# First four items of a routed FFN kernel in another order, two more items transposed by DMA

## The chip, the cores and the metric

One core of one Trainium2 chip. The metric is device microseconds of one execution; the kernel before has a median of 192.15 us over three runs (191.94, 192.15, 193.96).

## The reference, cut to what matters

```python
def _L0_xattn_ref(hidden, token_ids, Wg, Wu, Wd):      # Wg = Wu = Wd = ctx (4 x 512 x 512)
    expert_ids = min(clip(token_ids, 0, 24999) // 6250, 3)
    for e in range(4):
        g = silu(einsum('bsd,fd->bsf', hidden, Wg[e]))
        u = einsum('bsd,fd->bsf', hidden, Wu[e])
        y = einsum('bsf,df->bsd', g * u, Wd[e])
        out = where(expert_ids == e, y, out)
def _L0_ffn_ref(x, weight, bias):                       # 512 x 512
    alpha = mean(abs(weight))  # of each output row
    bw = where(weight >= 0, 1, -1) * alpha
    return x @ bw.T + bias
x = x + _L0_xattn_ref(layernorm(x), tokens, ctx, ctx, ctx)
x = x + _L0_ffn_ref(layernorm(x), L0_ffn_weight, L0_ffn_bias)
```

x is 2048 tokens by 512, float32. Each token goes through one of four experts, chosen by its token id.

## The kernel before

**Routing.** Tokens are sorted by expert with one-hot matmuls, and their rows of x are gathered in that order by indirect DMAs on POOL (`gather`) into the 16 tiles of 128 rows in `xs`. An "item" is one (expert, tile) pair; there are 19, since a tile in which the expert changes is done once for each. A mask folded into `item_scale` zeroes the rows of other experts. DVE makes the tables of this (`rows_in_item`, `scale_items`).

**Weights.** Each expert's 1 MB of float32 is split into two float16 parts, so that matmuls run on 16-bit data. ACT squares it (`square`, L394), PE sums the squares down the columns (`column_norms`, L934), DVE takes the largest and makes power-of-two scales of it (`scale_weights`, L559). ACT then writes the high part in two halves (`prep_hi`, L399) and DVE the rest (`prep_lo`, L551). This happens once for each of the experts 0 to 3, between the first items; with the data of this case items 0 to 3 need experts 0 to 3 to be ready at the latest (their code waits for expert i before item i).

**An item.** Statistics (`stats1`, DVE), two instructions on one column each on POOL for 1/sqrt(var) (`constants1`), the normalised rows `h` (`normalise`, DVE), transposed on PE (`transpose1`) into `ps_hT`, split into high (`make_hT_hi`, ACT) and rest (`rest_h`, DVE). `product1` is 12 matmuls of 512 columns: high by high, rest by high, and high by `ct_lo`, the last in two halves of which each waits for its `prep_lo` when the item is below 4. Then silu (ACT), `gate` (DVE), `transpose_g` (PE), a second split, `product2` (12 matmuls), and `residual` (DVE), which adds into `xs`. `residual(j)` overwrites rows which a later item of the same tile may still need, so it waits until `h` of item j+3 has been written (semaphore `s_h`).

From item 7 (`FIRST_BY_DMA`) `h` is not transposed on PE: ACT centres it (`norm1`), ACT and DVE write it as two float16 parts (`make_part1_hi`, `make_part1_lo`), and a DMA transpose from SP's queue (`transpose_parts1`) puts both parts into `hT`. The second layer does the same for each tile (`norm2`, `make_part_hi`, `make_part_lo`, `transpose_parts2`) and multiplies by the signs of the weight (`product3_parts`, 8 matmuls); its scale `alpha` comes from row sums on ACT (`sum_weights`), which SP writes to DRAM and reads back broadcast (L258, L260) ahead of all transposes in its queue.

**Order.** There is no scheduler: every engine runs its list of calls in the order written by hand, and semaphores order the engines. Items 0 to 2 have such a list each; from item 3 on a `body(i)` on each engine handles item i, the next items' preparation and tile i-5 or i-6 of the second layer. Instructions behind a waiting one on the same engine wait too. On SP the wait stands in the queue of DMAs.

## Time and profile before

| | |
|---|---|
| median of three runs | 192.15 us |
| the profiled execution, and its span | 191.35 us, 189.6 us |
| PE busy | 160.9 us (85%), 775 instructions |
| DVE busy | 137.2 us (72%) |
| POOL busy | 107.5 us (57%) |
| ACT busy | 88.5 us (47%) |
| granted TensorE clock, mean | 0.978 |
| share of the chain that ended last: POOL, issue, DVE, ACT, DMA | 21%, 20%, 10%, 8%, 8% |

The span goes from the first to the last instruction; the time around it is 1.75 us. "Busy" doesn't say what bounds a stage: PE is busy for nearly all of the time from 80 us on, and idle in places before 60 us. A granted clock of 1.0 is 2.4 GHz, 0.5 is 1.2 GHz.

### The profile page before, as it was taken

The numbers are of one execution on the slowest core, as the hardware profiler recorded it, in microseconds if no ns is written. First come the engines' busy times: TensorE is split into PE (matmuls) and PEld (weight loads), VectorE is DVE, ScalarE is ACT, GpSimd is POOL, SyncE is SP. The second block draws the span as 40 slices with busy tenths as digits, with TensorE's granted clock in tenths as the row PEclk, the third lists the DMA queues.
The fourth block names the chain that finished last, engine by engine and source line by source line (L and its number), as shares of the span: only waits on it lengthen the run. The fifth ranks groups of instructions, "written<-read, shape, count | busy, mean of one in ns | idle before, by whom it ended". The sixth has DMA issues, their size and how long they took to land.

```text
span 189.6 us, 2894 instructions
## 1 busy us (share of the span) xinstructions
PE 160.9 (85%) x775; PEld 79.8 (42%) x775; DVE 137.2 (72%) x295; ACT 88.5 (47%) x129; POOL 107.5 (57%) x148
## 2 busy tenths in 40 slices
PE   5697866649449998799999999999999999997870
PEld 1443332424225453355454554444444445544550
DVE  4888785960796598877886785967869679758780
ACT  5461744351453537635646456554654643454110
POOL 4273407372501124677866868669686687482862
PEclk9999999687999999999999999999999999999998
DMA  5769992534120002573453824537245562533412
GB/s 140 304 162 343 374 377 83 160 85 137 27 84 0 6 0 49 121 160 64 111 98 92 147 55 111 110 95 129 57 111 111 108 118 55 126 95 59 105 61 111
DMA packets 35214, 22.47 MB, mean 119 GB/s; under 512 B 29824, under 2 KB 29824, under 8 KB 35200
## 3 DMA queue, kind: packets, MB, share of 16 engines
q1 hardware_dynamic: 32640, 13.91, 32.2%
q0 software_dynamic: 2560, 8.39, 13.2%
q8 instruction: 7, 0.11, 0.3%
q14 instruction: 7, 0.06, 0.1%
HBM read 11.02 MB, written 4.20 MB: 80 GB/s over the span
## 4 chain that ended last, share of the span: by engine, by line
POOL 21%; issue 20%; DVE 10%; ACT 8%; DMA 8%; PE 5%; DVEq 4%; ACTq 1%; POOLq 1%; SPq 0%
POOL out_rows L348 9%; POOL out_rows_dram L353 7%; DMA alpha_dram<-row_abs 5%; ACT raw L450 4%; POOL rs L324 4%; DVEq L241 3%; DMA raw<-raw 3%; DVE raw L747 2%; PE ps_y L923 2%; DVE xs L726 1%; POOL var L321 1%; DVE bn L732 1%; PE ps_m L1001 1%; ACT silu L423 1%; PE ps_y L930 1%
## 5 line engine op out<-in xcount | busy, mean ns | idle before, releaser
L321 POOL TENSOR_SCALAR var<-mv 128x1 f32<-128x1 f32 x35 | 10.7, 307 | 44.4 <-DVE mv L700 29.1
L348 POOL TENSOR_TENSOR out_rows<-xs,scaled 128x512 f32<-128x512 f32 x14 | 22.4, 1602 | 16.8 <-issue 14.5
L1001 PE MATMUL ps_m<-raw 128*128 128x512 f16 x112 | 26.5, 379 | 1.0 <-DMA raw<-raw 1.0
L763 DVE SCALAR_TENSOR_TENSOR gu<-ps_z,item_scale,silu 128x512 f32<-128x512 f32 x18 | 13.5, 749 | 16.4 <-issue 8.3
L747 DVE SCALAR_TENSOR_TENSOR raw<-h,rs,raw 128x512 f16<-128x512 f32 x15 | 13.6, 906 | 15.3 <-ACT raw L450 15.3
L923 PE MATMUL ps_z<-ct_hi,hT 128*128 x72 | 19.4, 394 | 4.2 <-ACT ct_hi L403 3.9
L455 ACT ACTIVATE h<-xs,mv 128x512 f32<-128x512 f32 x16 | 11.5, 722 | 23.9 <-DVE mv L734 20.7
L324 POOL TENSOR_TENSOR rs<-var,minus_half 128x1 f32<-128x1 f32 x35 | 20.4, 584 | 2.9
L313 POOL DMA_INDIRECT xs<-in_x,token_of x16 | 16.3, 1018 | 9.3 <-DVE token_of L643 5.3
L442 ACT ACTIVATE gT_hi<-ps_gT 128x512 f16<-128x512 f32 x18 | 10.7, 597 | 20.5 <-PE ps_gT L909 20.2
L923 PE MATMUL ps_z<-ct_lo,hT 128*128 x72 | 18.6, 379 | 1.1 <-DVE ct_lo L555 1.1
L930 PE MATMUL ps_y<-ct_hi,gT_lo 128*128 x72 | 19.4, 393 | 0.0
L930 PE MATMUL ps_z<-ct_hi,hT 128*128 x72 | 18.9, 387 | 0.0
L339 POOL TENSOR_TENSOR xs<-xs,bias_bc 128x512 f32<-128x512 f32 x15 | 18.9, 1262 | 0.0
L923 PE MATMUL ps_y<-ct_hi,gT_hi 128*128 x72 | 18.5, 379 | 0.0
L923 PE MATMUL ps_y<-ct_lo,gT_hi 128*128 x72 | 18.5, 379 | 0.0
L353 POOL DMA_INDIRECT out_rows_dram<-out_rows,token_of x14 | 14.7, 1048 | 4.0 <-POOL out_rows L348 4.0
L1001 PEld LDWEIGHTS ps_m<-raw 128*128 128x128 f16 x112 | 10.9, 98 | 14.0 <-issue 1.4
L423 ACT ACTIVATE silu<-ps_z,item_scale 128x512 f32<-128x512 f32 x18 | 12.1, 671 | 9.4 <-issue 5.6
L450 ACT ACTIVATE raw<-h,rs 128x512 f16<-128x512 f32 x15 | 10.8, 722 | 11.2 <-POOL rs L324 11.2
L909 PE MATMUL ps_gT<-ident,gu 128*128 128x128 f32 x76 | 12.1, 283 | 3.2 <-DVE gu L763 3.0
L726 DVE SCALAR_TENSOR_TENSOR xs<-ps_y,item_scale,xs 128x512 f32 (+1 forms) x18 | 13.4, 746 | 1.9 <-PE ps_y L930 1.5
(166 smaller groups left out, 267.6 us busy)
## 6 DMA issues: line engine op xcount, KB each, us to landing
raw<-in_ctx_t SPq DMA_DIRECT2D x4, 1024.0 KB, 6.6
w_raw<-in_weight SPq DMA_DIRECT2D x1, 1024.0 KB, 12.8
wt_raw<-in_weight_t SPq DMA_DIRECT2D x1, 1024.0 KB, 14.3
xs<-in_x,token_of POOLq DMA_INDIRECT x16, 3.6
bias_bc<-in_bias SPq DMA_DIRECT2D x1, 256.0 KB, 14.2
alpha<-alpha_dram SPq DMA_DIRECT2D x1, 256.0 KB, 4.4
raw<-raw SPq DMA_TRANSPOSE x15, 3.1
out_rows_dram<-out_rows,token_of POOLq DMA_INDIRECT x14, 2.8
```

Source lines behind the costliest of these rows:

```text
L313: pool.indirect_dma_start(out=xs[:, j * D:(j + 1) * D], out_offset=None, in_=x, in_offset=bass.IndirectOffsetOnAxis(ap=token_of[:, j:j + 1 ...
L324: g.tensor_tensor(rs[:, j:j + 1], var[:, j:j + 1], minus_half[:], ALU.pow).then_inc(s_rs, 1)
L339: g.tensor_tensor(tile_of(xs, j), tile_of(xs, j), bias_bc[:], ALU.add).then_inc(s_xb, 1)
L348: g.tensor_tensor(out_rows[half][:], tile_of(xs, j), scaled[:], ALU.add).then_inc(s_out, 1)
L353: pool.indirect_dma_start(out=out, out_offset=bass.IndirectOffsetOnAxis(ap=places, axis=0), in_=rows, in_offset=None).then_inc(s_scattered ...
L423: a.activation(silu[:], z_bank(i)[:], ACT.Silu, scale=item_col(0, i)).then_inc(s_silu, 1)
L450: a.activation(parts[j % 2][:, 0:D], h2[:], ACT.Identity, scale=rs2[:, j:j + 1]).then_inc(s_part_hi, 1)
L726: v.scalar_tensor_tensor(tile_of(xs, tile), ps[:], item_col(2, j), tile_of(xs, tile), ALU.mult, ALU.add).then_inc(s_x1, 1)
L747: v.scalar_tensor_tensor(parts[j % 2][:, D:], h2[:], rs2[:, j:j + 1], parts[j % 2][:, 0:D], ALU.mult, ALU.subtract).then_inc(s_part_lo, 1)
L923: last = t.matmul(ps[:, cols], hi[:, k * P:(k + 1) * P], block, start=(start and k == 0), stop=(stop and k == KD - 1))
L930: last = t.matmul(ps[:, cols], lo[:, k * P:(k + 1) * P], block, start=False, stop=(stop and k == KD - 1))
L1001: last = t.matmul(ps[:], block, half_sign16[:, k], start=(part == 0 and k == 0), stop=(part == 1 and k == KD - 1))
```

## The change

Four edits of the order of the first items and one of a boundary:

1. `FIRST_BY_DMA` goes from 7 to 5: items 5 and 6 are centred on ACT and transposed by DMA. SP's queue holds their transposes, so the write and the read of alpha are placed between them (write ahead of the transposes of body 4, read ahead of those of body 5).
2. For items 0 to 4, `normalise` leaves DVE: ACT centres the rows into a new tile `centred` and POOL multiplies by `rs1` into `h`. The mask of these items gets the sign that centring turns.
3. `scale_items` (two or three small multiplications for each expert) goes from DVE to POOL.
4. POOL's gathers: three ahead of item 0, then one each between its other work, then two per body where there were four.
5. `squares` has two buffers, `column_norms` and `square` are placed elsewhere, and the filling matmuls (`warm`) are 6, 4 and 10 where they were 0, 9 and 9.

```diff
-FIRST_BY_DMA = 7
+FIRST_BY_DMA = 5
...
-        squares, ones_r = sb("squares", [P, KD * D], f32r), sb("ones_r", [P, P], f32r)
+        squares, ones_r = sb("squares", [P, 2, KD * D], f32r), sb("ones_r", [P, P], f32r)
...
-            for i in range(LAG, LAG + BY_DMA):
+            for i in range(FIRST_BY_DMA - 2, LAG + BY_DMA):
+                if i == LAG - 1:
+                    write_alpha()
+                if i == LAG:
+                    read_alpha()
...
+            def normalise(j):
+
+                pool.wait_ge(s_rs1, j + 1)
+                pool.wait_ge(s_centred, j + 1)
+                at_least(pool, s_hT_ps, j)
+                g.tensor_scalar(h[:], centred[:], rs1[:, j:j + 1], None, ALU.mult).then_inc(s_h, 1)
+
+            def scale_items(w):
+
+                if w == 0:
+                    pool.wait_ge(s_route, R["signed_of_expert"])
+                pool.wait_ge(s_scale, w + 1)
+                value = scale_bits[:, w].bitcast(f32)
+                signed = signed_of_expert[:, w].unsqueeze(1).broadcast_to([P, 2, NIP])
+                into = item_scale if w == 0 else scale_of_item
+                signal = s_item_scale if w == 0 else s_of_item
+                g.tensor_tensor(into[:, w, 0:2], signed,
+                                value[:, Z_SCALE:G_SCALE + 1].unsqueeze(2).broadcast_to([P, 2, NIP]), ALU.mult)\
+                 .then_inc(signal, 1)
+                g.tensor_tensor(into[:, w, 2:3], of_expert[:, w:w + 1],
+                                value[:, Y_SCALE:].unsqueeze(2).broadcast_to([P, 1, NIP]), ALU.mult)\
+                 .then_inc(signal, 1)
+                if w > 0:
+                    pool.wait_ge(s_of_item, 2 * w)
+                    g.tensor_tensor(item_scale[:, w], item_scale[:, w - 1], scale_of_item[:, w], ALU.add)\
+                     .then_inc(s_item_scale, 2)
+
...
                     in_=rows, in_offset=None).then_inc(s_scattered[half], 16)
             pool.wait_ge(s_token_of, 1)
-            for j in range(4):
+            for j in range(3):
                 gather(j)
             constants1(0)
+            normalise(0)
+            gather(3)
+            scale_items(0)
+            constants1(1)
+            normalise(1)
+            scale_items(1)
             gather(4)
-            constants1(1)
             gather(5)
             def body(i, half):
                 if has(i + 2, NI):
                     constants1(i + 2)
+                if i + 2 < FIRST_BY_DMA:
+                    normalise(i + 2)
+                if i + 2 < E:
+                    scale_items(i + 2)
                 if has(i - LAG - 1, NT):
                     finish(i - LAG - 1, half)
-                for j in range(6 + i * 4, min(NT, 10 + i * 4)):
+                for j in range(6 + i * 2, min(NT, 8 + i * 2)):
                     gather(j)
                 if has(i - LAG + 1, NT):
                     constants2(i - LAG + 1)
...
-                at_least(act, s_norm_ps, w)
-                a.activation(squares[:], raw[:, w].rearrange("p a d -> p (a d)"), ACT.Square).then_inc(s_squares, 1)
+                at_least(act, s_norm_ps, w - 1)
+                a.activation(squares[:, w % 2], raw[:, w].rearrange("p a d -> p (a d)"), ACT.Square).then_inc(s_squares, 1)
...
                              scale=scale_bits[:, w, W_SCALE:W_SCALE + 1].bitcast(f32)).then_inc(s_prep_hi, 1)
             def norm1(j):
+                tile = load(act, item_tile, j, NT - 1) if j > 0 else 0
+                act.wait_ge(s_stats1, j + 1)
                 if j < FIRST_BY_DMA:
+                    at_least(act, s_h, j)
+                    a.activation(centred[:], tile_of(xs, tile), ACT.Identity, bias=mv1[:, j, 0:1], scale=-1.0)\
+                     .then_inc(s_centred, 1)
                     return
-                tile = load(act, item_tile, j, NT - 1)
-                act.wait_ge(s_stats1, j + 1)
                 if j <= FIRST_BY_DMA:
                     at_least(act, s_hT_ps, j)
                 else:
...
             square(0)
             square(1)
             prep_hi(0, 0)
+            norm1(0)
             prep_hi(0, 1)
+            prep_hi(1, 0)
             make_hT_hi(0)
-            prep_hi(1, 0)
+            act.wait_ge(s_item_tile, 1)
+            norm1(1)
             prep_hi(1, 1)
             make_hT_hi(1)
+            make_silu(0)
             square(2)
-            make_silu(0)
             make_gT_hi(0, gT_hi)
+            norm1(2)
+            make_silu(1)
             prep_hi(2, 0)
-            make_silu(1)
             prep_hi(2, 1)
             make_hT_hi(2)
             make_gT_hi(1, gT_hi)
+            norm1(3)
             square(3)
             make_silu(2)
             prep_hi(3, 0)
             make_hT_hi(3)
+            norm1(4)
+            prep_hi(3, 1)
             make_gT_hi(2, gT_hi)
-            prep_hi(3, 1)
             sum_weights(0)
             for i in range(3, LAST_ITEM):
                 body(i)
...
-                tile_2 = load(dve, item_tile, i + 2, NT - 1) if i + 2 < FIRST_BY_DMA else None
-                if i + 2 < FIRST_BY_DMA:
-                    normalise(i + 2, tile_2)
...
             scale_weights(0)
             stats1(0, 0)
+            scale_weights(1)
             rows_in_item()
-            scale_items(0)
-            tile_1 = load(dve, item_tile, 1, NT - 1)
-            scale_weights(1)
-            stats1(1, tile_1)
-            normalise(0, 0)
+            stats1(1, load(dve, item_tile, 1, NT - 1))
+            rest_h(0)
             prep_lo(0, 0)
-            rest_h(0)
             prep_lo(0, 1)
-            normalise(1, tile_1)
-            scale_items(1)
+            tile_2, tile_3 = (load(dve, item_tile, j, NT - 1) for j in (2, 3))
             rest_h(1)
+            gate(0)
             prep_lo(1, 0)
-            gate(0)
             prep_lo(1, 1)
-            tile_2 = load(dve, item_tile, 2, NT - 1)
             stats1(2, tile_2)
+            scale_weights(2)
             rest_g(0)
-            scale_weights(2)
             gate(1)
-            normalise(2, tile_2)
-            scale_items(2)
             prep_lo(2, 0)
-            tile_3 = load(dve, item_tile, 3, NT - 1)
-            stats1(3, tile_3)
             rest_h(2)
             prep_lo(2, 1)
+            stats1(3, tile_3)
             rest_g(1)
-            normalise(3, tile_3)
+            tile_1, tile_4 = (load(dve, item_tile, j, NT - 1) for j in (1, 4))
             residual(0, 0)
-            tile_1, tile_4 = (load(dve, item_tile, j, NT - 1) for j in (1, 4))
             gate(2)
+            scale_weights(3)
             stats1(4, tile_4)
-            scale_weights(3)
-            scale_items(3)
             rest_h(3)
             prep_lo(3, 0)
             rest_g(2)
-            normalise(4, tile_4)
             residual(1, tile_1)
             prep_lo(3, 1)
-            tile_5 = load(dve, item_tile, 5, NT - 1)
-            stats1(5, tile_5)
+            stats1(5, load(dve, item_tile, 5, NT - 1))
             for i in range(3, LAST_ITEM):
                 body(i)
             tile_17, tile_18 = (load(dve, item_tile, j, NT - 1) for j in (LAST_ITEM - 1, LAST_ITEM))
...
             last.then_inc(s_slot_ps, 1)
             pe.wait_ge(s_ident, 1)
             pe.wait_ge(s_ones_r, 1)
+            warm(6)
             column_norms(0)
-            warm(9)
+            warm(4)
             column_norms(1)
-            warm(9)
+            warm(10)
             pe.wait_ge(s_token_of, 1)
             pe.wait_ge(s_item_expert, 1)
             load_expert(0)
             load_expert(1)
             transpose1(0)
             warm(2)
-            product1(0, expert[0], between=lambda: transpose1(1))
+            product1(0, expert[0])
+            transpose1(1)
+            product1(1, expert[1], between=lambda: transpose_g(0))
             column_norms(2)
-            product1(1, expert[1], between=lambda: transpose_g(0))
             load_expert(2)
             product2(0, expert[0], between=lambda: transpose1(2))
             transpose_g(1)
-            column_norms(3)
             product1(2, expert[2])
             load_expert(3)
             product2(1, expert[1], between=lambda: transpose1(3))
+            column_norms(3)
             transpose_g(2)
             for i in range(3, LAST_ITEM):
                 body(i)
```

## Rows read from the trace of the kernel before

**Rows 1.** Busy time of each engine by stretch: length, busy us (instructions), clock, DMA, GB/s

```profile
40.00:60.00 20.00, 14.33 (x63) 7.13 (x64) 10.47 (x22) 7.06 (x12) 6.32 (x9) 0.91 0.27 79
80.00:100.00 20.00, 20.00 (x100) 9.89 (x99) 15.97 (x28) 9.94 (x15) 14.51 (x17) 1.00 0.49 106
```

**Rows 2.** PE by time: start, us, line, tiles, count, idle before and its releaser

```profile
8.81 2.04 PE L939 MATMUL ps_half<-squares,ones_r 128*128 128x512 f32 x4 [1.14 <-ACT squares L397]
10.66 3.81 PE L893 MATMUL ps_warm<-warm_src 128*128 128x512 f16 x9
...
34.77 1.12 PE L909 MATMUL ps_hT<-ident,h 128*128 128x128 f32 x4 [3.35 <-DVE h L717]
...
40.77 1.57 PE L939 MATMUL ps_half<-squares,ones_r 128*128 128x512 f32 x4 [2.48 <-ACT squares L397]
...
53.53 1.03 PE L923 MATMUL ps_z<-ct_hi,hT 128*128 x4 [3.85 <-ACT ct_hi L403]
...
56.92 0.59 PE L923 MATMUL ps_z<-ct_lo,hT 128*128 x2 [1.06 <-DVE ct_lo L555]
57.35 0.60 PE L909 MATMUL ps_hT<-ident,h 128*128 128x128 f32 x4
```

**Rows 3.** Busy time by stretch as rows 1, before and after the second fall of the clock

```profile
37.98:41.39 3.41, 0.93 (x6) 0.59 (x5) 2.92 (x4) 2.40 (x2) 2.68 (x3) 1.00 0.19 48
41.39:44.80 3.41, 3.41 (x10) 1.24 (x9) 0.00 (x0) 0.00 (x0) 1.91 (x2) 0.50 0.69 196
```

**Rows 4.** The chain that ended last, in order of time: start, us, what

```profile
63.00 9.32 DMA alpha_dram<-row_abs
72.34 0.34 SPq L260
72.79 5.08 DMA raw<-raw
...
78.01 1.89 PE ps_m L1001 x8
```

**Rows 5.** DVE by time, columns as rows 2

```profile
13.26 0.21 DVE L676 TENSOR_TENSOR row_at_least<-item_row,first 128x80 f32<-128x80 f32 x1
...
14.47 0.28 DVE L690 TENSOR_TENSOR signed_of_expert<-of_expert,signed_in 128x80 f32<-128x80 f32 x1
...
30.10 0.68 DVE L564 TENSOR_REDUCE norm<-ps_half 128x1 f32<-128x512 f32 x1
...
31.50 0.17 DVE L575 TENSOR_SCALAR scale_bits<-exponent 128x4 int32<-128x4 int32 x1
...
34.18 0.54 DVE L717 TENSOR_SCALAR h<-xs,mv,rs 128x512 f32 x1
...
35.16 1.28 DVE L555 SCALAR_TENSOR_TENSOR ct_lo<-raw,scale_bits,ct_hi 128x1024 f16<-128x1024 f32 x1
36.35 0.68 DVE L698 BATCH_NORM_STATS2 bn<-xs 128x6 f32 x1
...
37.17 0.66 DVE L704 TENSOR_TENSOR hT<-ps_hT,hT 128x512 f16<-128x512 f32 x1
```

**Rows 6.** ACT by time, columns as rows 2

```profile
50.10 1.15 ACT L403 ACTIVATE ct_hi<-raw,scale_bits 128x1024 f16<-128x1024 f32 x1 [3.10 <-DVE scale_bits L575]
...
72.53 0.72 ACT L415 ACTIVATE h<-xs,mv 128x512 f32 x1
```

**Rows 7.** POOL by time, columns as rows 2

```profile
18.67 1.49 POOL L324 TENSOR_TENSOR rs<-var,minus_half 128x1 f32<-128x1 f32 x1
...
29.21 0.57 POOL L324 TENSOR_TENSOR rs<-var,minus_half 128x1 f32<-128x1 f32 x1
...
38.36 1.53 POOL L313 DMA_INDIRECT xs<-in_x,token_of  x1 [0.19 <-issue]
40.20 0.96 POOL L313 DMA_INDIRECT xs<-in_x,token_of  x1 [0.30 <-issue]
...
70.81 1.27 POOL L339 TENSOR_TENSOR xs<-xs,bias_bc 128x512 f32<-128x512 f32 x1
```

More of the change, by code:

```diff
@@ L255, in _, with write_alpha, read_alpha @@
             sp.dma_start(bias_bc[:], bias.partition_broadcast(P)).then_inc(s_bias, 16)
[L256 to L260 removed]
+            def write_alpha():
+                sp.wait_ge(s_row_abs, KD)
+                with nc.allow_non_contiguous_dma(reason="2 KB, once"):
+                    sp.dma_start(alpha_dram.rearrange("(b p) -> p b", p=P), row_abs[:]).then_inc(s_alpha_dram, 16)
+            def read_alpha():
+                sp.wait_ge(s_alpha_dram, 16)
+                sp.dma_start(alpha2[:], alpha_dram.partition_broadcast(P)).then_inc(s_alpha, 16)
             def transpose_parts1(j):
@@ L938, in column_norms @@
                 for k in range(KD):
-                    last = t.matmul(ps_half[:], ones_r[:], squares[:, k * D:(k + 1) * D], start=(k == 0),
+                    last = t.matmul(ps_half[:], ones_r[:], squares[:, w % 2, k * D:(k + 1) * D], start=(k == 0),
                                     stop=(k == KD - 1))
```

32 lines of the change are left out of this document (3 added, 29 removed).

## The prediction

> **What bounds the kernel now.** I read the busy time by stretch first. From 80 to 100 us PE is busy for 20.00 of 20.00 us at the full clock, so nothing done elsewhere can shorten that part. From 40 to 60 us it is busy for 14.33 of 20 and its mean clock is 0.91 [rows 1]. The time to be won lies before 60 us. PE's list by time says where: it waits 3.35 us for `h` of item 2, 2.48 us for the squares of expert 3, 3.85 us for the second half of that expert's `ct_hi`, and 1.06 us for `ct_lo` [rows 2]. All four are preparation of weights or rows that comes late; none is a matmul too many. After the idle stretch from 37.98 to 41.39 us, in which PE did 0.93 us of work, the granted clock is 0.50, that is 1.2 GHz, until 44.80 us [rows 3]. A fall like it follows the wait of 3.35 us. The last part of the start is a chain through SP: alpha's write takes 9.32 us to land, its read and the first transpose of the second layer are issued behind it, the transpose takes 5.08 us, and PE starts `product3` at 78.01 us [rows 4]. From there on PE is the bound, so **the gain is the amount by which that `product3` starts earlier.** I follow the lists of the engines up to it.
>
> **Durations.** A split, gate or residual of 512 columns on DVE or ACT follows the one before it by 0.6 to 0.7 us, `stats1` takes 0.82, half a `prep_lo` 1.19 to 1.28, `scale_weights` 30.10 to 31.67 = 1.57, the row tables 13.26 to 14.75 = 1.5 [rows 5]; half a `prep_hi` 1.15, centring 0.72 [rows 6]; two matmuls of 512 columns 0.43 at full clock [rows 2], so a product is 2.6 us and a transpose 0.45. `constants1` has 0.57 for its power and 0.2 to 0.3 around it, a gather 0.96 plus 0.30 [rows 7].
>
> **The unknown price: multiplying 128x512 by a column on POOL.** No row has it. DVE did the whole normalisation in 0.54 us [rows 5], and I take that as the lower end. POOL's nearest row is the addition of two 128x512 tiles, 1.27 us [rows 7]; I take this value, as it is the same engine and size. Upper end: the same engine beside a busy DVE, where a power took 1.49 us instead of 0.57 and a gather 1.53 instead of 0.96 [rows 7], that is about 1.6 to 2.6 times, so 2 to 3 us.
> The Trainium skill (GPSIMD Engine Reference, "Performance versus the Vector engine") gives about 0.77 us for a best-case loop over 512 elements and says that one input goes faster than two. By that estimate the two multiplications that stand in the path below would each be 0.5 us cheaper and the forecast 1 us lower. No row shows it.
>
> **Edit 5, the start.** Six filling matmuls at 0.42 us [rows 2] now stand ahead of the first `column_norms`. It started at 8.81 after 1.14 us of idleness; it now starts 7.7 + 2.5 = 10.2 and ends between 11.4 and 12.1, depending on the clock: 0.9 us later. The second one no longer waits for the first one's buffer, and comes after 4 fillers instead of 9. DVE's list becomes the limit: scales of expert 0 at 13.4, `stats1(0)` 14.3, scales of expert 1 16.0 (with a wait for its norm), tables 17.5, `stats1(1)` with a register load 18.6, `rest_h(0)` 19.3, two `prep_lo` 21.8. `product1(0)` ends at 22.3. Item 0's multiplication on POOL (15.3 to 16.5) is ready before DVE is and costs nothing.
>
> **Edits 2 and 3, items 1 and 2.** From 22.3: transpose of item 1 to 22.7, `make_hT_hi` 23.4, `rest_h` 24.1, `gate(0)` 24.8, two `prep_lo` 27.2. `product1(1)` ends at 27.7, `column_norms(2)` at 28.9, and DVE has the scales of expert 2 at 30.5; before it was 31.67 [rows 5], 1.2 us later. DVE has lost three normalisations (3 x 0.54) and two `scale_items` to get there. Then `rest_g`, `gate(1)`, ACT's two `prep_hi` to 32.7 and `make_hT_hi(2)` to 33.2, `rest_h(2)` 33.9, `prep_lo` 35.1, `stats1(3)` 35.9. `product1(2)` ends at 35.9. PE has no wait like the 3.35 us of before, since `h` of item 2 is made on POOL by 30.2, beside other work.
>
> **A new wait at item 3.** `product2(1)` needs `residual(0)`, and that needs `h` of item 3, now the end of a chain over three engines: `stats1(3)` 35.9, `constants1` 36.8, multiplication 38.1, `residual(0)` 38.9. PE idles for 3.0 us. `product2(1)` with a transpose in it ends at 41.9, `column_norms(3)` at 43.1 (the squares were made on ACT during the wait, so the 2.48 us are gone), scales of expert 3 at 44.75. Half of `prep_hi(3)` began with these scales at 50.10 before [rows 6], so this is 5.3 us earlier.
>
> **The second new wait.** ACT now has `prep_hi(3,0)`, a split, `norm1(4)` and `prep_hi(3,1)`: 1.05 + 0.5 + 0.65 + 1.15, to 48.1, and `product1(3)` starts 48.1 against 53.53. On POOL, `scale_items(3)` waits for the scales, and queued behind it are two gathers and then `constants1(4)` with its multiplication: 44.75 + 0.8 + 2.6 + 0.85 + 1.3 = 50.3. `residual(1)` waits for that on DVE and the last `prep_lo(3,1)` is behind `residual(1)`: 51.0, 52.3. `product1(3)` ends at 52.8; before it was 57.35 [rows 2]. **4.5 us earlier.**
> The clock takes something back. PE idles for 3.0 us at 36 and for 4.6 us from 43.5. In the rows such idleness was followed by 3.4 us at 1.2 GHz [rows 3]. After the second one it would hit the first 8 matmuls of `product1(3)` (1.7 becomes 3.4 us, to 51.5) while the last four wait until 52.3 anyway, so I charge 0.4 us.
>
> **Edit 1, items 5 and 6.** PE loses two transposes (0.9 us), DVE two splits and two normalisations but gains two `make_part1_lo`, ACT gets four instructions for two. SP issues the transpose of item 5 at about 56; it lands some 3 us later than that and PE asks for it after 61. So it is hidden. Bodies 3 and 4 on DVE run 53.4 to 66.6 without a rest and `gate(5)` is ready for PE at 67.8. That is ahead of what SP allows: ACT's last row sum comes 4.6 us earlier with the rest, at 58.4; alpha lands 58.4 + 9.32 = 67.7; read and transpose: 68.1 + 5.08 [rows 4]; `product3(0)` at 73.3 against 78.01. **4.7 us**, less the 0.4 of the clock. The 0.9 us that PE saved is spent waiting there. Write and read of alpha keep the wait they had, and the transpose of item 6, issued between them, is not needed before 68.
>
> **Edit 4.** Four gathers instead of six are out before 20 us; the later ones still land 10 us or more before their `stats1`, except that they stand in POOL's list as counted above. Price elsewhere: nothing.
>
> **Sum.** 4.3 us off the profiled execution of 191.35 (span 189.6 and 1.75 around it) gives 187.05. The median of before is 192.15, 0.8 above it: 192.15 - 4.3 = 187.85; I say 187.8.
>
> **Rivals.**
> - *More is won (0.19).* If the POOL multiplication costs what DVE paid (0.54), both new waits shrink by 0.7 us each; and if the fillers let PE reach the full clock before its first `column_norms`, another 0.7 goes. Gain 6.4, time 185.7. Against it: alpha's landing would have to move as well, which it does only as far as `product1(3)` does.
> - *The clock falls at the first new wait too (0.10).* `product2(1)` and `column_norms(3)`, 4.2 us of PE work in the path, would run 3.4 us at half speed: 1.7 us. Time 189.5. For it: 0.93 us of work in 3.41 was followed by the fall [rows 3]. Against: before and after this wait PE is busy without a break.
> - *Alpha lands late (0.10).* Its write took 9.32 us with little else moving; it now runs beside four gathers and two transposes. Each us more shows in full at `product3(0)`. With 3 us more, 190.8.
> - *DVE holds POOL up, and it is slower (0.07).* The mechanism is the stretching seen at 18.67 and 38.36 [rows 7]. If all POOL work in the path were stretched so, items 1 and 2 lose 0.7 us each, item 3 0.9 + 1.3, and item 4 0.9 + 1.3 + 2 x 0.57: 6.9 us in all, and 194.7. It decides against the change from 4.3 us on. Against it: at items 3 and 4 DVE stands waiting for just this POOL work, so little runs beside it. The Trainium skill (SBUF — State Buffer, "SBUF: two separate sides", on the port pair that VectorE and GpSimd share) says that the pair is held for a whole instruction and the loser fully blocks. The two stretched rows agree with that; the case of this rival is that the rule strikes on the path.
>
> The forecast has the remaining 0.54. The bounds of the multiplication alone give 186.4 to 190. **Range 184.6 to 190.9**: it leaves out the slower rival, the worst of alpha, and the best of the first rival. A measurement here tells about 1% from no change, that is 1.9 us. Faster by more: the forecast, the first rival, and part of the clock's (0.80); within 1%: mostly the alpha and clock rivals (0.12); slower 0.08.
>
> **What would show it.** PE: `product1(2)` ends near 36, a wait of about 3 us for `residual(0)` (for `xs`, no longer for squares), `product1(3)` starts near 48 and not 53.5. DVE: an idle stretch ahead of `residual(0)` and `residual(1)` ended by POOL's `h`. POOL: the multiplication near 1.3 us. SP: alpha's write some 4.6 us earlier and still 9 us long, and PE waiting for it ahead of the first `product3`, more than the 1 us of before. Wrong would be a POOL multiplication over 2 us, a clock of 0.5 from 39 on, or an alpha that lands after 70. Stages after 80 us should be the same, only shifted.

## The result and the profile after

The changed kernel takes 198.64 us in the median (195.76 to 201.17) where the kernel before, on the same chip, takes 192.05 (190.02 to 194.17): a ratio of 1.031, 95% interval 1.024 to 1.038. The forecast was 187.8. The profiled execution of the changed kernel took 199.07 us, with a span of 196.9; it is one of its slower ones, and the ratio is taken over the others, so the 7.3 us between the two spans are more than the 3.1%, which are 5.9 us.

First the busy time by stretch, on the columns of [rows 1] (length, then busy us and instructions of PE, PEld, DVE, ACT and POOL, then PE's clock, the DMA share and GB/s), in the kernel after:

```profile
40.00:60.00 20.00, 12.55 (x48) 6.29 (x49) 9.58 (x17) 7.42 (x13) 9.76 (x13) 0.83 0.18 52
```

Before, this stretch had 14.33 us of PE at a clock of 0.91 [rows 1]. It was to be the one that gets fuller; it got emptier and slower. PE's list by time shows where (start, us, line, tiles, count, idle before it and its releaser):

```profile
36.48 1.03 PE L936 MATMUL ps_z<-ct_lo,hT 128*128 x4
...
40.89 1.62 PE L936 MATMUL ps_y<-ct_hi,gT_hi 128*128 x4 [3.38 <-DVE xs L754]
...
51.81 1.88 PE L936 MATMUL ps_z<-ct_hi,hT 128*128 x4 [4.69 <-ACT ct_hi L448]
...
57.48 0.59 PE L936 MATMUL ps_z<-ct_lo,hT 128*128 x2 [1.87 <-DVE ct_lo L609]
...
73.96 0.66 PE L922 MATMUL ps_gT<-ident,gu 128*128 128x128 f32 x4 [1.63 <-DVE gu L791]
...
79.84 1.88 PE L936 MATMUL ps_z<-ct_hi,hT 128*128 x4 [5.22 <-DMA hT<-raw]
81.52 1.91 PE L936 MATMUL ps_z<-ct_lo,hT 128*128 x4
83.23 1.91 PE L943 MATMUL ps_z<-ct_hi,hT 128*128 x4
84.93 2.19 PE L1014 MATMUL ps_m<-raw 128*128 128x512 f16 x8
```

Two things are to be seen. `product1(3)` starts at 51.81, only 1.7 us earlier than the 53.53 of [rows 2], and its last two matmuls, held 1.87 us by `ct_lo`, end at 57.9, 0.6 us later than before. So **the start gained nothing** in this execution. In the profiles of e1 and e3 below, with the same order up to this point, it gained 1.0 us: there the clock didn't fall behind the wait of 3.4 us, and `product1(3)` ends at 56.4 and 56.3. Then, ahead of `product1(6)` at 79.84, there is a wait of 5.22 us for a transpose by DMA, which had no counterpart before, and the twelve matmuls behind it take 5.1 us instead of 2.6. `product3(0)` starts at 84.93 against 78.01 [rows 4]: **6.9 us lost between 74 and 85**. After it the two traces run side by side, 7.3 us apart.

SP's queue after, in the same columns, and then the chain that ended last (start, us, what):

```profile
61.72 1.35 SPq L273 DMA_TRANSPOSE hT<-raw  x1
63.56 0.38 SPq L261 DMA_DIRECT2D alpha_dram<-row_abs  x1
67.47 1.24 SPq L273 DMA_TRANSPOSE hT<-raw  x1
76.67 0.34 SPq L265 DMA_DIRECT2D alpha<-alpha_dram  x1
```

```profile
66.66 0.76 DVE raw L767
...
67.47 12.24 DMA hT<-raw
...
79.84 3.59 PE ps_z L936 x8
```

The transpose of item 6 is issued at 67.47, as soon as DVE has its parts, while alpha's write is in flight since 63.56, and it takes 12.24 us; the one of item 5 before it took 3.8. The write itself takes 13.1 us instead of 9.32 [rows 4]. POOL issued the gathers of tiles 14 and 15 at 65.49 and 66.80, also behind the write, and they take 12.0 and 12.4 us. The write ends at 76.7, the gathers at 77.5 and 79.2, the transpose at 79.7. What the DMA engines do in the meantime, and the clock after it, by stretch (the DMA share is the time of all packets over that of the 16 engines, and can pass 1):

```profile
66.00:72.00 6.00, 6.00 (x32) 2.92 (x30) 5.25 (x11) 3.30 (x6) 3.99 (x6) 1.00 1.03 57
72.00:75.00 3.00, 0.99 (x6) 0.42 (x4) 1.17 (x2) 0.56 (x1) 1.02 (x2) 1.00 0.33 14
75.00:78.00 3.00, 0.00 (x0) 0.00 (x0) 0.00 (x0) 0.00 (x0) 0.00 (x0) 0.55 0.67 110
78.00:81.00 3.00, 1.16 (x3) 0.50 (x4) 0.51 (x1) 1.21 (x2) 0.00 (x0) 0.50 1.17 174
81.00:84.00 3.00, 3.00 (x8) 1.03 (x7) 2.93 (x6) 0.93 (x2) 0.98 (x3) 0.50 0.59 117
```

From 66 to 72 us the DMA share is 1.03 and yet only 57 GB/s move; from 78 to 81, with the write landed, 1.17 of share move 174. The engines count as busy with packets that hardly advance, and most of that time is the gathers' packets: from 67 to 80 us they have 62.6% of the 16 engines' time, for 0.52 MB. After the wait the granted clock is 0.50 until 84, that is 1.2 GHz.

POOL's list shows the unknown price of the prediction:

```profile
14.90 1.58 POOL L348 TENSOR_SCALAR h<-centred,rs 128x512 f32<-128x512 f32 x1 [0.22 <-ACT centred L456]
20.00 3.28 POOL L348 TENSOR_SCALAR h<-centred,rs 128x512 f32<-128x512 f32 x1
...
38.39 1.58 POOL L348 TENSOR_SCALAR h<-centred,rs 128x512 f32<-128x512 f32 x1
48.34 0.25 POOL L359 TENSOR_TENSOR scale_of_item<-signed_of_expert,scale_bits 128x40 f32<-128x40 f32 x1 [8.38 <-DVE scale_bits L629]
49.59 1.06 POOL L322 DMA_INDIRECT xs<-in_x,token_of  x1 [0.37 <-issue]
50.95 1.71 POOL L322 DMA_INDIRECT xs<-in_x,token_of  x1 [0.30 <-issue]
53.68 1.58 POOL L348 TENSOR_SCALAR h<-centred,rs 128x512 f32<-128x512 f32 x1
```

The multiplication is 1.58 us for items 0, 2, 3 and 4, and 3.28 for item 1, whose start is beside two `prep_lo` halves on DVE (19.44 to 21.91 us). Item 4's stands behind two gathers and ends at 55.3, where 50.3 was forecast.

### The profile page after: what moved, and what is told of

It is laid out like the page before. It is cut to its first block, busy times and chain, and to the rows that moved or that the text cites. A ratio compares the mean times of both kernels' runs of the same rounds, so it can differ in the third digit from the quotient of the medians.

```text
span 196.9 us, 2908 instructions
## 1 busy us (share of the span) xinstructions
PE 162.7 (83%) x769; PEld 79.2 (40%) x769; DVE 133.0 (68%) x277; ACT 93.6 (48%) x136; POOL 121.9 (62%) x164
## 4 chain that ended last, share of the span: by engine, by line
POOL 26%; issue 17%; DVE 17%; PE 15%; ACT 9%; DMA 7%; DVEq 5%; ACTq 1%; POOLq 1%; SPq 0%
POOL out_rows L384 9%; POOL out_rows_dram L389 6%; DMA hT<-raw 6%; ACT raw L498 5%; POOL rs L333 4%; DVEq L242 4%; PE ps_y L936 3%; POOL h L348 3%; PE ps_z L936 3%; DVE ct_lo L609 3%; DVE raw L775 2%; DVE xs L754 2%; PE ps_half L952 2%; POOL xs L322 1%; POOL var L330 1%
## 5 line engine op out<-in xcount | busy, mean ns | idle before, releaser
L936 PE MATMUL ps_z<-ct_hi,hT 128*128 x72 | 20.2, 406 | 11.1 <-DMA hT<-raw 5.2
L322 POOL DMA_INDIRECT xs<-in_x,token_of x16 | 19.5, 1221 | 9.5 <-DVE token_of L679 5.2
L775 DVE SCALAR_TENSOR_TENSOR raw<-h,rs,raw 128x512 f16<-128x512 f32 x15 | 13.6, 904 | 15.6 <-ACT raw L498 15.6
L936 PE MATMUL ps_z<-ct_lo,hT 128*128 x72 | 19.7, 393 | 2.7 <-DVE ct_lo L609 2.7
L936 PE MATMUL ps_y<-ct_hi,gT_hi 128*128 x72 | 19.1, 389 | 3.4 <-DVE xs L754 3.4
L333 POOL TENSOR_TENSOR rs<-var,minus_half 128x1 f32<-128x1 f32 x35 | 19.6, 561 | 2.9
L943 PE MATMUL ps_z<-ct_hi,hT 128*128 x72 | 20.0, 404 | 0.6 <-DVE hT L740 0.6
L936 PE MATMUL ps_y<-ct_lo,gT_hi 128*128 x72 | 19.4, 393 | 0.0
L943 PE MATMUL ps_y<-ct_hi,gT_lo 128*128 x72 | 18.5, 379 | 0.0
L490 ACT ACTIVATE gT_hi<-ps_gT 128x512 f16<-128x512 f32 x18 | 10.7, 594 | 12.8 <-PE ps_gT L922 12.5
L767 DVE SCALAR_TENSOR_TENSOR raw<-h,rs,raw 128x512 f16<-128x512 f32 x14 | 11.4, 812 | 7.4 <-ACT raw L479 7.4
L498 ACT ACTIVATE raw<-h,rs 128x512 f16<-128x512 f32 x15 | 10.8, 722 | 11.5 <-POOL rs L333 11.5
L479 ACT ACTIVATE raw<-h,rs 128x512 f16<-128x512 f32 x14 | 10.1, 722 | 12.3 <-DMA hT<-raw 7.2
```

Source lines behind the costliest of these rows:

```text
L322: pool.indirect_dma_start(out=xs[:, j * D:(j + 1) * D], out_offset=None, in_=x, in_offset=bass.IndirectOffsetOnAxis(ap=token_of[:, j:j + 1 ...
L333: g.tensor_tensor(rs[:, j:j + 1], var[:, j:j + 1], minus_half[:], ALU.pow).then_inc(s_rs, 1)
L498: a.activation(parts[j % 2][:, 0:D], h2[:], ACT.Identity, scale=rs2[:, j:j + 1]).then_inc(s_part_hi, 1)
L775: v.scalar_tensor_tensor(parts[j % 2][:, D:], h2[:], rs2[:, j:j + 1], parts[j % 2][:, 0:D], ALU.mult, ALU.subtract).then_inc(s_part_lo, 1)
L936: last = t.matmul(ps[:, cols], hi[:, k * P:(k + 1) * P], block, start=(start and k == 0), stop=(stop and k == KD - 1))
L943: last = t.matmul(ps[:, cols], lo[:, k * P:(k + 1) * P], block, start=False, stop=(stop and k == KD - 1))
```

## The experiments

**Theory A**: the loss is a collision. Alpha's write, in flight, holds up whatever other DMA is issued behind it, on any queue, until it lands. Edit 1 put the transpose of item 6 there, where PE soon needs it; edit 4 put gathers there, which lengthen the write. **Rival B**: SP's own queue is the cause, a transpose behind a write in one queue. **Rival C**: the new start (edits 2, 3 and 5) costs the time, and the transpose is late because its parts are. Ratios are to the kernel before, beside which each ran, with 95% intervals.

**e1, another queue.**

```diff
-                if i == LAG - 1:
-                    write_alpha()
+                    # ACT, body 3, behind sum_weights(1)
+                    a.dma_start(alpha_dram.rearrange("(b p) -> p b", p=P), row_abs[:]).then_inc(s_alpha_dram, 16)
```

> The changed kernel with alpha's write (2 KB in 4-byte pieces) issued from ACT's queue instead of SP's. In the trace after the change the transpose of item 6, issued on SP at 67.47, lands 12.24 us later (3.0 is usual), and alpha's write, issued at 63.56, lands 13.1 us later. Theory A: the 4-byte writes to DRAM hold up the DMA engines themselves, for every queue. Then the transpose of item 6 still takes 8 to 12 us, PE still waits some 5 us for it, and the time stays near 198. Theory B (rival): the transpose only stands behind the write in SP's own queue. Then it lands in 3 to 4 us, the wait of 5.2 us and the stretch at the lower clock after it (2.6 us) go, and the time is about 191.

1.0299 (1.0222 to 1.0375), no better. DMA issues from 58 to 70 us (median us to landing at the end of the line):

```profile
xs<-in_x,token_of POOLq DMA_INDIRECT x4, 7.6
hT<-raw SPq DMA_TRANSPOSE x2, 7.8
alpha_dram<-row_abs ACTq DMA_DIRECT2D x1, 2.0 KB, 12.3
```

The transpose of item 6, issued on SP's queue at 65.78, takes 11.8 us behind a write on ACT's (the 7.8 is the middle of both transposes), and PE waits 4.8 us. Rival B falls.

**e2, the write earlier.**

```diff
+            write_alpha()      # SP, ahead of its loop
+            read_alpha()
...
+            act.wait_ge(s_gu, 3)
+            sum_weights(0)
+            sum_weights(1)     # ACT, ahead of prep_hi(3, 0)
```

> The changed kernel with the row sums for alpha moved ahead of prep_hi(3, 0) on ACT, where ACT idles 7.7 us for the scales of expert 3, and write and read of alpha ahead of all transposes on SP. By both theories alpha's write is over before the transpose of item 6 is issued: that transpose lands in 3 to 4 us, PE does not wait for it, the clock does not fall behind it. 6.9 us of the 7.3 that the changed kernel's span is longer stand there, so about 191 to 192. If instead the transposes of items 5 and 6 are slow for another reason (too many transposes close together), the wait stays and the time is near 198. Theory A adds: gathers that are in flight during alpha's write, some 44 to 54 us, take much longer than their 3.5 us to land.

1.0027 (0.9990 to 1.0065). The write is issued at 45.22, lands 10.3 us later, and the transpose of item 6 takes 6.1. No PE wait for a DMA. The two gathers issued while the write was in flight, at 50.36 and 51.72, took 7.0 and 6.4 us, where the same two take 3.5 to 4.2 in the kernel after, without a write beside them: as theory A asks. The 3% go when write and transpose are apart, the new start being untouched: rival C can't explain the loss. But nothing is won either, so the start is worth about zero.

**e3, the orders without edit 1; e4, edit 1 without the orders.**

```diff
-FIRST_BY_DMA = 5
+FIRST_BY_DMA = 7               # e3, in the kernel after
...
-FIRST_BY_DMA = 7
+FIRST_BY_DMA = 5               # e4, in the kernel before, with the SP order of after
```

> The changed kernel with FIRST_BY_DMA = 7 and alpha's write and read ahead of all transposes, as before: the order edits alone. If the collision with alpha's write is the loss, this is at 190 to 193, within 1% of before: in the trace after the change z of item 3 ended 0.6 us later than before, so the order edits alone gain nothing or little. If the order edits themselves (POOL's 1.58 to 3.28 us multiplications, clock falls) are the loss, it is at 195 or more.

> The kernel before with FIRST_BY_DMA = 5 and SP's queue in the changed kernel's order: the DMA edit alone. Theory of the collision: alpha's write is issued near 63 as before, the transpose of item 6 some us behind it lands late by 5 us or more, PE waits and falls to the lower clock: 195 to 199. If the loss needs the order edits, it stays at 190 to 192.

1.0052 (1.0005 to 1.0099) and 1.0002 (0.9958 to 1.0047). Each half costs next to nothing; together they cost 3.1%. The issues of e4 say why. SP's queue by time:

```profile
64.99 0.38 SPq L260 DMA_DIRECT2D alpha_dram<-row_abs  x1
69.17 2.10 SPq L272 DMA_TRANSPOSE hT<-raw  x1
73.78 0.34 SPq L264 DMA_DIRECT2D alpha<-alpha_dram  x1
```

Here the transpose is behind the write too, and lands 4.8 us after its issue, at 73.97, with the write (8.8 us, 73.8). No gather is near, so the write keeps its 9 us, and the transpose is just in time. The collision was there in e4, for nothing. In e3 the write (from 61.95) takes 9.2 us with four gathers issued around it, at 60.54, 61.91, 66.59 and 67.95, and they take 10.0, 9.4, 6.2 and 6.2 us: the first, issued ahead of the write, is held too. No transpose stands behind it that PE needs before its landing. So two gathers behind the write didn't lengthen it here, where no transpose was in flight.

**e5, the gathers out earlier: four to a body.**

```diff
-                for j in range(6 + i * 2, min(NT, 8 + i * 2)):
+                for j in range(6 + i * 4, min(NT, 10 + i * 4)):
```

> The changed kernel with four gathers per body as before (6 to 9 behind scale_items(2), 10 to 13 behind scale_items(3), 14 and 15 in body 2), so that fewer are in flight with alpha's write. The DMA edit alone (e4) gave 1.0002 of before, though its transpose of item 6 also stood behind alpha's write and landed only with it; no gathers were near it there. If three things must meet (alpha's 4-byte writes, gathers behind them, the transpose), the write here lands in about 9 us instead of 13 and the transpose of item 6 with it; PE asks for it at about 76 (later than 74, since two more gathers stand ahead of item 4's constants on POOL and cost up to 2.5 us), so no wait or under 1 us: 193 to 195. If the write alone decides, the transpose still takes 9 to 12 us and PE waits 3 us or more: 197 to 200.

1.0484 (1.0390 to 1.0578), and the expected size was far off. The write is back to 8.8 us and the wait for the transpose of item 6 is gone, though `product3(0)` now waits 2.41 us for its own; but four gathers now stand on POOL ahead of each `constants1`. PE's list:

```profile
43.49 1.86 PE L936 MATMUL ps_y<-ct_hi,gT_hi 128*128 x4 [5.87 <-DVE xs L754]
...
63.54 1.01 PE L936 MATMUL ps_z<-ct_lo,hT 128*128 x2 [4.15 <-DVE ct_lo L609]
```

`residual(0)` is waited for 2.5 us longer and `product1(3)` ends at 64.3 instead of 57.9. A gather ahead of item 3's or item 4's constants delays PE; this measures edit 4's place in POOL's list, which the prediction had counted, from the bad side.

**e6, alpha without a DMA.** ACT scales the identity by `row_abs` into four blocks, PE sums their columns with ones ahead of body 5, ACT copies the sum to `alpha2`.

```diff
+            def spread_alpha():
+                pe.wait_ge(s_norm, E)
+                pe.wait_ge(s_diag, KD)
+                for b in range(KD):
+                    last = t.matmul(ps_half[:, b * P:(b + 1) * P], ones[:], diag[:, b], start=True, stop=True)
```

> The changed kernel without the two DMAs of alpha: ACT writes four diagonal 128x128 matrices of the row sums, PE multiplies them by ones into ps_half (ahead of body 5), ACT copies that to alpha2. Everything else, gathers too, stays. Theory A: the transpose of item 6 lands in 3 to 6 us, no PE wait for it, and no fall of the clock at 77 us. The first product3 no longer waits for alpha's read either. 7 us less than the changed kernel, plus some 0.5 for the added matmuls: 191 to 192. Rival: the gathers and transposes alone collide; then the wait remains at 3 us or more, 195.

0.9988 (0.9940 to 1.0036). No PE wait for a DMA, and the added matmuls take 0.9 us of PE (68.18 to 69.08).

**e9, the gathers out of the write's way by another road:** 6 to 10 after item 3's multiplication, where POOL waits 8.38 us for the scales of expert 3, 11 and 12 in body 2, 13 to 15 in body 3.

```diff
+            IDLE_GATHERS = {1: (6, 11), 2: (11, 13), 3: (13, 16)}
...
-                for j in range(6 + i * 2, min(NT, 8 + i * 2)):
-                    gather(j)
```

> The changed kernel with only POOL's gathers in other places: 6 to 10 behind item 3's multiplication and ahead of scale_items(3), where POOL idles 8 us for the scales of expert 3, 11 and 12 in body 2 and 13 to 15 in body 3. Alpha's write stays in SP's queue ahead of the transpose of item 6. Theory of three that must meet: no gather is issued behind the write, so the write lands in about 9 us, the transpose of item 6 with it, and PE waits under 2 us for it instead of 5.2. Besides, constants1(4) no longer stands behind two gathers: residual(1) comes up to 3 us earlier. Together 190 to 192. If write and transpose alone make the loss, the transpose lands 9 to 12 us after its issue and PE waits 4 us or more: 196 to 198.

1.0017 (0.9967 to 1.0067). The transpose of item 6, issued at 66.25 behind a write of 10.7 us (from 60.45), lands after 5.1 us, with the write again, and PE doesn't wait for it. What the DMA engines did, by share in 40 equal slices, first in e9 from 66 to 72 us (0.15 us each) with the transpose's time to landing, then in the kernel before from 63 to 72 (0.225 each), with the write's:

```profile
DMA  0000000002999999997000000000000000000000
hT<-raw SPq DMA_TRANSPOSE x1, 5.1
...
DMA  0020630000000000000000000000000000000000
alpha_dram<-row_abs SPq DMA_DIRECT2D x1, 2.0 KB, 9.3
```

The packets of the transpose are over by 68.9, and the engines then stand idle; yet it counts as landed only at 71.35, 0.2 us after the write, which lands at 71.15. In e4 and e5 too the packets are over 1.7 us or more before the landing, and that comes 0.2 us after the write's. **With no gather behind the write, it is the landing that waits, with the transpose's packets long over.** The write is alike: in the kernel before its packets are over by 65 us, and it lands at 72.3. e9 is no clean price of the gathers behind the write, since the start moves too: `product1(3)` ends at 54.8, but `gate(5)` is waited for 2.31 us, and the clock falls behind that.

**e13, the same 2 KB in fewer pieces.** Each partition writes its four numbers as one piece of 16 bytes: 128 pieces instead of 512. The layout in DRAM is then another and nothing undoes that, so each column of the output gets the scale of another one: this kernel times the write and doesn't compute the reference. All instructions and the other transfers are those of the kernel after.

```diff
-                sp.dma_start(alpha_dram.rearrange("(b p) -> p b", p=P), row_abs[:]).then_inc(s_alpha_dram, 16)
+                sp.dma_start(alpha_dram.rearrange("(p b) -> p b", p=P), row_abs[:]).then_inc(s_alpha_dram, 16)
```

> The changed kernel with alpha written as one 16-byte piece from each partition (128 pieces instead of 512 of 4 bytes). The layout in DRAM is then another, so the output's scale for each column is permuted; nothing else is left out. If the number of small pieces makes the write slow, it lands in 3 to 5 us, the transpose of item 6 in 4 to 6, and the time is 191 to 193. If it is the end of any such small write to DRAM (with gathers and a transpose behind it), it stays at 9 us or more and the time at 196 or more.

1.0000 (0.9951 to 1.0049). DMA issues from 58 to 70 us:

```profile
alpha<-alpha_dram SPq DMA_DIRECT2D x1, 256.0 KB, 5.4
xs<-in_x,token_of POOLq DMA_INDIRECT x5, 3.7
hT<-raw SPq DMA_TRANSPOSE x2, 4.7
alpha_dram<-row_abs SPq DMA_DIRECT2D x1, 2.0 KB, 1.9
```

The order of work is that of the kernel after, gathers and transposes in their places, and the write takes 1.9 us instead of 13.1. Gathers and transposes have medians of 3.7 and 4.7 us, where this view of the kernel after has 8.0 and 8.0; the transpose of item 6 itself takes 5.9 instead of 12.2. **It is this write, and its small pieces, that hold the others up**, not the number of transfers. The 3.1% are all there. Fewer pieces, larger pieces and another order in DRAM came together in this edit; which of them counts isn't shown.

**e14, only the two gathers behind the write moved**, from body 4 to body 6.

```diff
-                for j in range(6 + i * 2, min(NT, 8 + i * 2)):
+                for j in range(6 + i * 2, 8 + i * 2) if i < 4 else range(14, NT) if i == 6 else ():
```

> The changed kernel with only the two gathers that were issued behind alpha's write (of tiles 14 and 15, at 65.5 and 66.8) moved to body 6. Everything up to alpha's write is as in the changed kernel, the slow start too. Three that must meet: write lands in 9 to 10 us, the transpose of item 6 with it, some 73, before PE asks at 74.4: no wait, 191 to 193. If write and transpose suffice: 196 or more.

1.0176 (1.0081 to 1.0272), where 191 to 193 us were expected and 195.63 measured. The write lands 9.6 us after 64.16, not 13.1, and the wait of 5.22 us at `product1(6)` is gone; so these gathers do lengthen write and wait, here where transposes are in flight too. But PE's list shows a wait that was not forecast, one step on:

```profile
79.97 1.89 PE L1014 MATMUL ps_m<-raw 128*128 128x512 f16 x8 [2.22 <-DMA raw<-raw]
```

`product3(0)` needs alpha's read and its own transpose, which come behind the write as before [rows 4]. It starts 5 us earlier than in the kernel after, and 2 us later than before. Of the 3.1%, this run takes back 1.3, by two ratios whose intervals just overlap; the traces carry the reading.

**The start: e7, e8, e10.** All without the collision. e7 is e2 with idle matmuls in the two waits; e8 is e2 with DVE instead of POOL multiplying for items 3 and 4; e10 is e8 with the gathers of e9.

```diff
+            warm(8)            # e7, ahead of product2(1)
+            warm(14)           # e7, ahead of product1(3)
...
+            normalise(3)       # e8 and e10, on DVE, ahead of residual(0)
+            normalise(4)       # ahead of residual(1)
```

> e2 (row sums and alpha early) with filling matmuls in PE's two idle stretches: 8 ahead of product2(1), 14 ahead of product1(3) (1.7 and 3.0 us, in waits of 3.4 and 4.7). If the clock falls cost time in the order edits, product2(1) to column_norms(3) runs 1.5 us shorter, and the kernel is 1.5 to 2 us faster than e2: 190 to 190.5. If the clock costs nothing there (POOL and DVE set the pace), it is at e2's 192.

> e2 with the multiplications of items 3 and 4 on DVE instead of POOL (same place in the path, 0.54 for 1.58 us). In the path residual(0) waited for item 3's and residual(1), with prep_lo(3, 1) behind it, for item 4's. If my sum failed by POOL's price, this gives back about 1.0 us at each: 190 to 190.5. If DVE's own list or the clock sets the pace, it is at 192.

> e8 (alpha early, multiplications of items 3 and 4 on DVE) with the gathers placed as in e9. If the two gathers ahead of constants1(4) were a term of the path as I had them (2.6 us in the sum, 1.02 + 1.81 + 0.6 in e8), product1(3) ends 1.5 to 2 us earlier than in e8 (54.0 there), and the kernel gains 1 to 2 us on e8's ratio 0.9925: 0.982 to 0.987. If DVE's list or the later wait for gate(5) (2.3 us in e8) sets the pace, it stays at 0.992.

| run | median us | ratio to before | interval |
|---|---|---|---|
| e2 | 192.07 | 1.0027 | 0.9990 to 1.0065 |
| e7 | 191.25 | 0.9937 | 0.9898 to 0.9977 |
| e8 | 190.62 | 0.9925 | 0.9868 to 0.9981 |
| e10 | 190.48 | 0.9905 | 0.9847 to 0.9962 |

In e2 the granted clock was 0.66 from 52 to 57 us; in e7 it is 1.00 from 51 to 56, `product1(3)` starts at 51.01 instead of 52.64, waits 3.33 us for `ct_lo`, and ends 1.6 us earlier. The clock falls behind that wait instead (0.70 from 56 to 60), and `product3(0)` starts at 77.77 against 77.72 in e2. So the traces don't show where the 0.9 points between the two ratios, of different comparisons, come from. In e8 the wait for `residual(0)` is 2.46 instead of 3.38 us and `product1(3)` ends at 54.0, 4.7 us earlier than in e2 (1.0 of it was there at the start of `product1(2)`, ahead of what e8 changes, and the clock didn't fall behind the first wait). It doesn't keep that: at item 5 PE waits 2.33 us for `gate(5)` instead of 1.48, the clock is 0.57 from 72 to 76 us behind it, and `product3(0)` starts 1.2 us earlier than in e2 (76.52). That DVE is late there because it has two multiplications more is likely and not shown. e10 adds nothing that can be measured to e8.

**All cures together: e11, e12, e15.** e11 is e10's order with alpha made by PE and both groups of idle matmuls. e12 is e11 without edit 1. e15 is e11 with two buffers, and two semaphores, for the parts of `h`.

```diff
-FIRST_BY_DMA = 5
+FIRST_BY_DMA = 7               # e12, DVE normalises items 5 and 6
...
-        parts1 = raw[:, 1, 2].bitcast(f16)
+        parts1s = [raw[:, 1, n].bitcast(f16) for n in (2, 3)]   # e15
```

> Everything that helped together: e10's order, alpha spread by PE and no DMA of alpha (its four matmul groups in the wait for the scales of expert 3), fillers of 8 and 10 in the two idle stretches. Sum: e8 0.9925, gathers 1 to 2 us, clock at product2(1) and product1(3) 1 us, no wait for alpha's read: 0.975 to 0.982 of before, 187 to 188.5. If bodies 3 to 5 are bound by DVE and ACT, whatever comes before them, 0.985 to 0.99.

> e11 with items 5 and 6 transposed on PE as before (FIRST_BY_DMA = 7; their multiplications on DVE). Tells what the DMA edit is worth once alpha is out of its way: e4 had it at 0 (1.0002). If PE's 0.9 us of transposes count there, this is 0.5 to 1 us slower than e11; if body 4 on DVE and ACT sets gate(5), it is equal or faster by up to 1 us, since centring on ACT and the extra part for items 5 and 6 go.

> e11 with two buffers for the parts of h, so that ACT need not wait for the transpose of item 5 (6 us from issue to landing there) before it writes the parts of item 6. In e11 ACT waited 2.1 us for that, DVE 2.2 behind it, gate(5) came 2.3 us late for PE and the clock fell. If that chain is what makes e11 3.2 us slower than e12, this is 2 to 3 us faster than e11: 187 to 188. If the late landing for product1(5) itself (0.7 us) or DVE's list decides, under 1 us: 189 to 190.

e11: 189.90 us, 0.9916 (0.9875 to 0.9957). e12: 186.66, 0.9783 (0.9728 to 0.9838). e15: 187.70, 0.9761 (0.9673 to 0.9850). PE's list of e12:

```profile
51.93 0.59 PE L954 MATMUL ps_z<-ct_lo,hT 128*128 x2 [1.24 <-DVE ct_lo L616]
...
70.52 1.89 PE L1032 MATMUL ps_m<-raw 128*128 128x512 f16 x8
```

`product1(3)` ends at 52.4 and `product3(0)` starts at 70.52, 7.5 us earlier than before; the span is only 5.9 us shorter than before's. So an order like the new one, without edit 1, is worth what was forecast once it is freed of alpha's write, of POOL's multiplications for items 3 and 4, and of the gathers ahead of the constants, and PE is kept busy in the waits. That the ratio of 0.978 meets the forecast's 0.977 is partly luck: the gain of 7.5 us at `product3(0)` is 3.2 more than the 4.3 forecast, and 1.6 of it are lost later. Which of the four gives how much of it, these runs tell only as far as e2 to e10 do. Why e11 is 3.2 us slower than e12 is in ACT's list of e11:

```profile
63.43 0.72 ACT L481 ACTIVATE raw<-h,rs 128x512 f16<-128x512 f32 x1 [2.11 <-DMA hT<-raw]
```

The parts of item 6 wait for the buffer that the transpose of item 5 is still reading: issued at 57.39, it took 6 us beside gathers. DVE's `gate(5)` stands behind that, PE waits 2.31 us for it and the clock falls (0.58 from 72 to 76 us). With two buffers this wait of PE is 0.26 us and the fall is gone. Against before, each in its own comparison, e15 is 1.5 points better than e11 and level with e12; by the medians it is 2.2 us faster than e11 and 1.0 slower than e12, and its `product3(0)` starts at 72.74, 2.2 us later than e12's. So the one buffer is most of the 3.2 us, and not surely all. e12 and e15 both beat the two kernels given.

## Why the prediction was wrong, step by step

- **What bounds the kernel: right.** From `product3(0)` on the traces are parallel, and its start (+6.9 us) is nearly all of the 7.3 us between the two spans.
- **The transpose of item 6, "issued between them, is not needed before 68": the step that failed.** The place was right, 67.47, and so was the need (PE asked at about 74.6). It was costed at nothing because 3 us fit in between. It took 12.24, and PE lost 5.22 of waiting and 2.5 at 1.2 GHz. The row for it was there: in [rows 4] a 2 KB write takes 9.32 us, nearly twice the 5.08 of the transpose of a whole tile, and nothing in the profile of before shows how another transfer fares beside it. That was an unknown, and had to be bounded by the write's own end. The runs show in its place that the transpose lands with the write or behind it (e4, e5, e9, e1, and 12.24 us here), and takes 5.9 us when the write is short (e13).
- **The rival "alpha lands late" had the right place and only the second victim.** It said that the write would run beside gathers and transposes and be longer (13.1 us, 3.8 more: as the rival had it), but priced that only at `product3(0)`. The first to pay was the transpose issued behind it, which `product1(6)` needs just ahead of `product3(0)`. The price that the rival named was real and hidden behind this one: by an estimate from these rows, read and transpose after 76.7 are 0.4 + 5.08 us, so `product3(0)` couldn't have started before 82.2, and in e14 it waits 2.22 us so.
- **Edit 4, "price elsewhere: nothing": wrong.** e14 takes 1.3 of the 3.1 points back by moving two gathers away from the write, e9 all of them by moving the rest too, with a part from the earlier start.
- **Edit 1 hidden: wrong a second time**, in a way that needs no alpha: one buffer for the parts of two items. e11 is 3.2 us slower than e12, and a second buffer gives 2.2 of that back (e15).
- **The multiplication on POOL, taken as 1.27 (0.54 to 3): mis-sized.** It is 1.58 alone and 3.28 beside `prep_lo`. The forecast end of `product1(2)`, 35.9, was measured as 37.4; 0.7 us of that is PE's wait for item 1's multiplication at 23.33. The upper bound is also too low by the prediction's own terms: 3 us in both waits give 187.8 + 2 x 1.7 = 191.2, and not 190.
- By an estimate from the Trainium skill (GPSIMD Engine Reference, "Performance versus the Vector engine") it would have been about 0.77 us, and faster than a form with two inputs; by this trace one input takes 1.58 us and two take 1.27 [rows 7]. The measurement decides.
- The Trainium skill's rule on the port pair that VectorE and GpSimd share (SBUF — State Buffer, "SBUF: two separate sides") is again borne out in direction, by 3.28 against 1.58 us. Of the multiplications it struck only item 1's; items 3 and 4 had 1.58 us each with DVE standing still, as argued against that rival. In e9, where item 4's starts while a `prep_lo` runs on DVE, it takes 2.58.
- **The two new waits: right in place and nearly in size,** 3.38 (3.0 forecast) and 4.69 (4.6).
- **The clock, charged 0.4 us: mis-sized.** It fell at the first new wait too, as the rival of 0.10 had it: `product2(1)` begins with 1.62 us for four matmuls, against 1.03 at full clock, and the granted clock was 0.53 from 41 to 44 us and 0.66 from 51 to 56. In e7, with PE kept busy, `product1(3)` starts 1.6 us earlier than in e2. The fall behind the first wait isn't certain: in e1 and e3, with the same order and the same wait of 3.4 us, the clock stayed at 1.00 from 38 to 47 us, and `product1(3)` starts at 50.3 and 50.2 instead of 51.8. Behind the second wait it fell in all three.
- **`product1(3)` to end at 52.8: 57.9.** It started 3.7 us late: 1.5 from `product1(2)`, 0.4 from the first wait, some 1.6 from the clock, by e7 against e2 and by e1 and e3 against this one. The rest is `ct_lo`, behind `residual(1)`: from the scales of expert 3 to the end of item 4's multiplication it was 7.0 us (48.26 to 55.26) and not 5.55, with the two gathers in between taking until 52.7. In e12, with DVE multiplying, the gathers elsewhere and PE kept busy, it ends at 52.4. Alpha's write went with it: issued at 63.56, where the forecast had 58.4 and the kernel before 63.00.

What stays open: which mechanism holds the other transfers. Shown is that they wait across queues (e1, e3), that without gathers it is the landing that waits while the packets are over (e9), and that the write's time goes from 13.1 to 1.9 us with a quarter of the pieces (e13). Nor is it shown why two gathers behind the write lengthen it by 3.5 us (e14 against the kernel after) when in e3, with no transpose about and the two issued 4.6 and 6.0 us behind it, they don't.

## What to carry to other kernels

Before a transfer that PE needs soon is moved in time, list every DMA in flight around it on all queues, and bound it by the landing of the slowest one; a tiny write that takes long in the profile is a sign, and the repair is to give it contiguous pieces (as e13 does, with the order put right where it is read), to issue it early (e2) or to do without it (e6). Two edits that each measure as nothing can cost 3% together when they meet in one resource, so each pair wants a look, not only each part. An order won at the start is only as good as its last input: count the instructions of the slowest queue ahead of it, and keep PE busy over the waits that remain.

## What the hardware showed that was not expected

- A write of 2 KB in 512 pieces of 4 bytes takes 8.8 to 13.1 us, and in 128 pieces of 16 bytes 1.9. With the long one in flight, the transpose of item 6 takes 12.2 us and the gathers up to 12.4, on other queues too; with the short one (e13) the same transpose takes 5.9 and the gathers 3.7 in the median.
- A transpose whose packets were over by 68.9 us landed at 71.35, 0.2 us after the write of another transfer (e9): the time to landing isn't the time of the packets. The write's own 9.3 us in the kernel before are mostly such waiting too, with its packets over by 65 us.
- The Trainium skill (DMA: Bandwidth & Descriptors, "Why small descriptors are slow (HBM only)") gives small pieces a fixed overhead per packet. The direction agrees with e13; a quarter of the pieces made it seven times shorter, more than a fixed cost for each piece gives.
- PE's clock fell to 1.2 GHz after waits of 3.4, 4.7 and 5.2 us in the kernel after; in e1 and e3 it didn't fall behind the one of 3.4, and in e7, with 8 and 14 idle matmuls in the first two, it was 1.00 from 40 to 44 and from 51 to 56 us.
